# A GNN layer on eight cores: order of the front, filler products, and all gate products split in two parts

### Which function is being tuned?

```python
h = max(layernorm(x), 0)                      # (32, 256, 128)
c = relu(bn1(conv1d(h, conv1_w)))             # 1 tap
c = bn2(conv1d(c, conv2_w, pad=8))            # 17 taps
x_conv = relu(h + c)
s = h @ w_se.T + b_se                         # 3 numbers for each node
A = exp(-dist(s, s)) * adj
msg = relu(h @ w_msg.T + b_msg)
x_nmp = A @ msg
gi = concat([x_conv, x_nmp]) @ w_ih.T + b_ih
gh = h @ w_hh.T + b_hh
r, z = sigmoid(gi_r + gh_r), sigmoid(gi_z + gh_z)
n = tanh(gi_n + r * gh_n)
out = x + (1 - z) * n + z * h
```

### Which lines change?

- Front, TensorE: 9 filler products for 8; the message bias becomes a product over all 128 partitions (the rows of `brow` below the first are zero); 3 filler products after the statistics of both halves, 2 between the transposes of the halves; the first lot of messages stands between the two `conv1` products.
- Front, other engines: the statistics and moments of both halves come before the normalization of either; VectorE normalizes 3 tiles of each half and ScalarE 1 (before: 2 and 2); GpSimd makes `rstd` of both halves before the batch-norm scale; the bias row is loaded after the vectors.
- Loads: mask, gate weights and residual are issued once the first part of the tap weights is there.
- First convolution group: the pair products come first, then the feature transposes, then the own products.
- Gates: the convolution part is split as the others are, with a high part made by ScalarE and a low part by VectorE. For each piece all of R is made, then N, then Z. Both last pair products stand ahead of the gates of piece 1.
- Update: `(1 + z) h / 2 + res` is no longer made for each piece; VectorE makes `res + h` once and then `cand - h`, a product with `tz - 1` and the sum.

```diff
-WARM_UP = 8
+
+WARM_UP, KEEP_UP, BETWEEN = 9, 3, 2
 BANK = 512
...
+BY_DVE = (3, 3)
...
-        brow = sb("brow", [1, MSGW])
+        brow = sb("brow", [P, MSGW])
...
-        wg_hi, wg_lo = sb("wg_hi", [P, 2, 3 * P], f32r), sb("wg_lo", [P, 2, 3 * P], f32r)
+        wg_hi, wg_lo = sb("wg_hi", [P, 3, 3 * P], f32r), sb("wg_lo", [P, 3, 3 * P], f32r)
...
+            sp.wait_ge(s_w2a, 16)
             sp.dma_start(mask[:], mask_t).then_inc(s_mask, 16)
...
-            pool.wait_ge(var_c, 1)
-            pool.tensor_tensor(scale_c[:], tmp_c[:], minus_half[:, 0:2], ALU.pow).then_inc(pow_c, 1)
...
+            pool.wait_ge(var_c, 1)
+            pool.tensor_tensor(scale_c[:], tmp_c[:], minus_half[:, 0:2], ALU.pow).then_inc(pow_c, 1)
...
-            act.dma_start(brow[:], b_row).then_inc(s_row, 16)
             act.dma_start(vcol[:], vec_col).then_inc(s_vec, 16)
+            act.wait_ge(row_zero, 1)
+            act.dma_start(brow[0:1], b_row).then_inc(s_row, 16)
...
+            def conv_high(q):
+                act.wait_ge(xp_done, q + 1)
+                act.activation(piece(xc_hi, q), piece(xc, q), ACT.Relu).then_inc(xr_done, 1)
...
             norm_apply(0)
+            norm_apply(1)
             h_evac(0)
-            norm_apply(1)
             h_evac(1)
             act.wait_ge(bias_set, 1)
             conv1_evac(0)
+            se_evac(0)
             conv1_evac(1)
+            se_evac(1)
+            se_evac(2)
             for q in range(len(MSG_LOTS)):
-                act.wait_ge(ms_mm, q + 1)
-                at, v = msg_lot(q)
-                act.activation(se[:, at], v[:, :, P:P + 3], ACT.Copy).then_inc(se_act, 1)
-            for q in range(len(MSG_LOTS)):
-                at, v = msg_lot(q)
-                act.activation(msg[:, at], v[:, :, 0:P], ACT.Relu).then_inc(ms_act, 1)
-
-            own_evac(0)
+                msg_evac(q)
+
             act.wait_ge(ft_mm, 1)
             act.activation(feat_t[:].rearrange("p a k n -> p (a k n)"), bank[B_FEAT][:], ACT.Copy).then_inc(ft_act, 1)
+            own_evac(0)
             h_high(0)
             h_high(1)
             act.wait_ge(s_wg, 16)
-            act.activation(wg_hi[:], wg_sb[:, 0:2], ACT.Copy).then_inc(wgh_done, 1)
+            act.activation(wg_hi[:], wg_sb[:], ACT.Copy).then_inc(wgh_done, 1)
             for b in range(CORE_B):
                 affinity(b)
             own_evac(1)
+            conv_high(0)
             agg_evac(0)
             agg_evac(1)
             hidden_n(0)
             hidden_n(1)
             own_evac(2)
-            for q in range(len(PIECES)):
+            reset_tanh(0)
+            cand_tanh(0)
+            update_tanh(0)
+            conv_high(1)
+            conv_high(2)
+            for q in (1, 2):
                 reset_tanh(q)
+                cand_tanh(q)
                 update_tanh(q)
-                cand_tanh(q)
 
         @block.vector
...
+            def conv_low(q):
                 dve.wait_ge(xp_done, q + 1)
-                dve.tensor_scalar(piece(xc, q), piece(xc, q), 0.0, None, ALU.max).then_inc(xc_done, 1)
+                dve.wait_ge(xr_done, q + 1)
+                dve.scalar_tensor_tensor(piece(xc_lo, q), piece(xc, q), 0.0, piece(xc_hi, q).bitcast(f32), ALU.max,
+                                         ALU.subtract).then_inc(xc_done, 1)
...
+            def carried(k):
+                dve.tensor_tensor(xh[:, halves(k)], res[:, halves(k)], h[:, halves(k)], ALU.add).then_inc(xh_done, 1)
+
+            def step(q):
+                dve.wait_ge(cand_done, q + 1)
+                dve.tensor_tensor(piece(cand, q), piece(cand, q), piece(h, q), ALU.subtract).then_inc(di_done, 1)
 
             def update(q):
-                dve.wait_ge(cand_done, q + 1)
+                dve.wait_ge(di_done, q + 1)
                 dve.wait_ge(tz_act, q + 1)
                 dve.scalar_tensor_tensor(piece(cand, q), piece(tz, q), 1.0, piece(cand, q), ALU.subtract, ALU.mult)\
-                    .then_inc(nk_done, 1)
-                dve.wait_ge(nk_done, q + 1)
-                dve.wait_ge(zr_done, q + 1)
-                dve.scalar_tensor_tensor(packed(final[:, OUT_AT[q]], q), piece(cand, q), -0.5, piece(zr, q), ALU.mult, ALU.add)\
+                    .then_inc(up_done, 1)
+
+            def result(q):
+                dve.wait_ge(up_done, q + 1)
+                dve.wait_ge(xh_done, 1 + (q > 0))
+                dve.scalar_tensor_tensor(packed(final[:, OUT_AT[q]], q), piece(cand, q), -0.5, piece(xh, q), ALU.mult, ALU.add)\
                     .then_inc(y_done, 1)
...
             norm_moments(0)
+            norm_stats(1)
+            norm_moments(1)
+            norm_apply(0)
             dve.wait_ge(s_vec, 16)
             dve.tensor_scalar(tmp_c[:], vcol[:, V_V1:V_V2 + 1:4], EPS, None, ALU.add).then_inc(var_c, 1)
             dve.tensor_tensor(bias_c[:, 2:4], vcol[:, V_IR:V_IZ + 1], vcol[:, V_HR:V_HZ + 1], ALU.add).then_inc(gate_sum, 1)
-            norm_stats(1)
-            norm_apply(0)
-            norm_moments(1)
+            dve.tensor_copy(bias_c[:, 4:5], vcol[:, V_IN:V_IN + 1])
+            norm_apply(1)
...
+            dve.wait_ge(pad_set, 1)
+            dve.wait_ge(c1_act, 1)
+            quarter_differences(0, ROW1, ROW3)
...
-            dve.tensor_tensor(wg_lo[:], wg_sb[:, 0:2], wg_hi[:].bitcast(f32), ALU.subtract).then_inc(wgl_done, 1)
+            dve.tensor_tensor(wg_lo[:], wg_sb[:], wg_hi[:].bitcast(f32), ALU.subtract).then_inc(wgl_done, 1)
+            quarter_differences(2, dif_1[:, 1], dif_3[:, 0])
...
             residual(ODD)
+            conv_low(0)
             agg_low(0)
             agg_low(1)
             add_own(2)
+            dve.wait_ge(s_res, 16)
+            carried(0)
+            carried(1)
             reset(0)
             candidate(0)
+            step(0)
+            update(0)
             add_pair(1, PAIR[2][0])
-            carried(0)
-            update(0)
+            result(0)
+            conv_low(1)
             add_pair(2, PAIR[2][1])
+            conv_low(2)
             for q in (1, 2):
                 reset(q)
                 candidate(q)
-                carried(q)
+                step(q)
                 update(q)
+                result(q)
 
         @block.tensor
...
-                pe.matmul(o, ones[0:1], brow[:].unsqueeze(1).to_broadcast([1, nt, MSGW]), start=True, stop=False)
+                pe.matmul(o, ones[:], brow[:].unsqueeze(1).to_broadcast([P, nt, MSGW]), start=True, stop=False)
+
+            def keep_busy(n):
+                for _ in range(n):
+                    pe.matmul(bank[B_WARM][:, 0:P], ones[:], ones[:], start=True, stop=True)
...
-            def gates_before(q):
-                hid, ag = [piece(x, q) for x in (h_hi, h_lo)], [piece(x, q) for x in (agg_hi, agg_lo)]
-                for b, g in ((B_R[q], G_R), (B_Z[q], G_Z)):
-                    split_gate(gate_bank(b, q), g, HID, *hid, True, False)
-                    split_gate(gate_bank(b, q), g, AGG, *ag, False, False)
-                split_gate(gate_bank(B_IN[q], q), G_N, AGG, *ag, True, False)
-
-            def gates_after(q):
-                pe.wait_ge(xc_done, q + 1)
-                gate(B_R[q], q, G_R, CON, False, True).then_inc(r_mm, 1)
-                gate(B_IN[q], q, G_N, CON, False, True).then_inc(in_mm, 1)
-                gate(B_Z[q], q, G_Z, CON, False, True).then_inc(z_mm, 1)
+            def gate(o, g, q, srcs):
+                for n, src in enumerate(srcs):
+                    if src == CON:
+                        pe.wait_ge(xr_done, q + 1)
+                        pe.wait_ge(xc_done, q + 1)
+                    hi, lo = {HID: (h_hi, h_lo), AGG: (agg_hi, agg_lo), CON: (xc_hi, xc_lo)}[src]
+                    last = split_gate(gate_bank(o, q), g, src, piece(hi, q), piece(lo, q), n == 0, src == CON)
+                return last
+
+            def gates(q):
+                gate(B_R[q], G_R, q, (HID, AGG, CON)).then_inc(r_mm, 1)
+                gate(B_IN[q], G_N, q, (AGG, CON)).then_inc(in_mm, 1)
+                gate(B_Z[q], G_Z, q, (HID, AGG, CON)).then_inc(z_mm, 1)
 
             pe.wait_ge(ones_set, 1)
...
-            for _ in range(WARM_UP):
-                pe.matmul(bank[B_WARM][:, 0:P], ones[:], ones[:], start=True, stop=True)
+            keep_busy(WARM_UP)
             pe.wait_ge(s_row, 16)
             for q in range(len(MSG_LOTS)):
                 message_bias(q)
+            pe.wait_ge(st_done, 2)
+            keep_busy(KEEP_UP)
             pe.wait_ge(ident_set, 1)
             transpose_x(0)
+            keep_busy(BETWEEN)
             transpose_x(1)
             pe.wait_ge(s_w1, 16)
             conv1(0)
+            pe.wait_ge(s_wm, 16)
+            messages(0)
             conv1(1)
-            pe.wait_ge(s_wm, 16)
-            for q in range(len(MSG_LOTS)):
-                messages(q)
-
-            pe.wait_ge(c1_act, 1)
-            pe.wait_ge(s0123_done, 1)
```

(87 more changed lines are left out.)

### What does the profiler show before the change?

The page is one execution under the profiler, slowest core; times in us unless marked ns, Lnnn a source line. Parts: engine busy times, 40 slices in busy tenths (PEclk is TensorE's granted clock), DMA queues, the critical chain, the costliest instruction groups (busy, mean ns, idle before and its releaser), DMA issues.

```text
span 58.1 us, 694 instructions; the slowest of 8 cores (57.1 to 58.1 us)
## 1 busy us (share of the span) xinstructions
PE 51.6 (89%) x235; PEld 40.3 (69%) x235; DVE 33.0 (57%) x89; ACT 20.8 (36%) x40; POOL 4.1 (7%) x13
## 2 busy tenths in 40 slices
PE   2999996799999999999999999999999999998000
PEld 2996533634798888678888888887647998994000
DVE  1009665855498349599944744040044599896930
ACT  0810044645528594087100229330047100544500
POOL 4400826000000000000000000000000000000000
PEclk9999999999999999999999999999999999999995
DMA  0788899999630000000000000000000000400102
GB/s 0 163 255 158 238 265 279 333 308 328 244 129 14 0 0 11 0 6 0 0 0 0 0 0 0 0 0 0 0 0 0 0 0 11 181 0 31 59 3 87
DMA packets 1877, 4.51 MB, mean 78 GB/s; under 512 B 337, under 2 KB 850, under 8 KB 1746
## 3 DMA queue, kind: packets, MB, share of 16 engines
q1 hardware_dynamic: 1728, 4.46, 25.5%
q10 hardware_dynamic: 146, 0.01, 0.2%
HBM read 3.94 MB, written 0.52 MB: 77 GB/s over the span
## 4 chain that ended last, share of the span: by engine, by line
PE 73%; DVE 7%; DMA 6%; issue 3%; POOL 3%; POOLq 2%; ACT 1%; DVEq 0%
PE bank L542 30%; PE bank L550 7%; DMA xt<-x_tok 6%; PE bank L535 6%; PE bank L509 6%; PE bank L555 5%; PE bank L557 5%; PE bank L556 5%; PE bank L522 4%; PE bank L504 2%; PE bank L528 2%; POOLq L57 2%; POOL rstd L209 2%; DVE stats L316 2%; POOL scale_c L204 1%
## 5 line engine op out<-in xcount | busy, mean ns | idle before, releaser
L542 PE MATMUL bank<-quart,w_sb 128*128 128x256 f32 x52 | 11.9, 379 | 0.0
L542 PEld LDWEIGHTS bank<-quart,w_sb 128*128 128x128 f32 x52 | 9.7, 189 | 1.8 <-issue 0.5
L550 PE MATMUL bank<-xc,wg_sb 128*128 128x256 f32 (+1 forms) x18 | 5.7, 450 | 0.0
L264 ACT ACTIVATE tr<-bank,bias_c 128x256 f32<-128x256 f32 (+1 forms) x3 | 1.6, 545 | 9.4 <-PE bank L550 9.4
L574 PE MATMUL bank<-ones 128*128 128x128 f32 x16 | 3.8, 431 | 1.1 <-DVE ones L405 1.1
L542 PE MATMUL bank<-dif,w_sb 128*128 128x256 f32 x18 | 4.3, 385 | 0.0
L550 PEld LDWEIGHTS bank<-xc,wg_sb 128*128 128x128 f32 x18 | 3.3, 189 | 1.3 <-issue 1.0
L574 PEld LDWEIGHTS bank<-ones 128*128 128x128 f32 x16 | 3.5, 330 | 1.1 <-DVE ones L405 1.1
L377 DVE SCALAR_TENSOR_TENSOR tr<-tr,ghn 128x256 f32<-128x256 f32 (+1 forms) x3 | 1.5, 515 | 4.4 <-ACT tr L264 4.3
L517 PE MATMUL bank<-brow,ones 1*128 1x396 f32 (+1 forms) x6 | 3.9, 816 | 0.0
L542 PEld LDWEIGHTS bank<-dif,w_sb 128*128 128x128 f32 x18 | 3.3, 188 | 0.8 <-issue 0.3
(11 more groups left out here) (89 smaller groups left out, 87.4 us busy)
## 6 DMA issues: line engine op xcount, KB each, us to landing
mask<-mask_t SPq DMA_DIRECT2D x1, 1024.0 KB, 12.4
w_sb<-w SPq DMA_DIRECT2D x1, 576.0 KB, 8.3
wg_sb<-wg SPq DMA_DIRECT2D x1, 576.0 KB, 13.3
xt<-x_tok SPq DMA_DIRECT2D x2, 256.0 KB, 3.7
w_sb<-w SPq DMA_DIRECT2D x1, 512.0 KB, 9.1
res<-x_chan SPq DMA_DIRECT2D x1, 512.0 KB, 13.9
out<-final SPq DMA_DIRECT2D x1, 256.0 KB, 2.3
out<-final SPq DMA_DIRECT2D x2, 128.0 KB, 1.9
```

The lines of the kernel that those rows point to most:

```text
L542: last = pe.matmul(o, w2_sb[:, w], seq[:, :, t:t + QN], start=t == 0, stop=t == len(at) - 1)
L550: return pe.matmul(gate_bank(bank_, q), wg_sb[:, src, of], piece(xc, q), start=first, stop=last_)
```

### What were the times without the change?

| what | before |
| --- | --- |
| time, median of 3 runs | 60.15 us (60.13 to 60.48) |
| profiled execution, its own time | 59.88 us |
| its span on the slowest core (core 2) | 58.1 us |
| TensorE products, busy | 51.6 us (89%) |
| VectorE, busy | 33.0 us (57%) |
| ScalarE, busy | 20.8 us (36%) |
| GpSimd, busy | 4.1 us (7%) |
| loaded from HBM, written | 3.94 MB, 0.52 MB |
| mean granted TensorE clock, core 2; the other cores | 0.989; 0.924 to 0.979 |

### Faster or slower?

The edit saved 7.5% of the run time.

The changed kernel takes 55.77 us (median of 4, 55.43 to 56.71) against 60.14 us: ratio 0.9246, 95% interval 0.9156 to 0.9335. Timed again beside the last experiment, it took 55.43 us (6 runs) against 60.21, ratio 0.9256 (0.9192 to 0.9320). The medians take every execution of a job; the ratios leave out those in which one die ran longer at a lower granted clock (with the bias over one partition put back, one of 64.29 us) and those over 1.5% above the kernel's fastest.

A forecast was written before the change was run, and what follows sets the result against it. TensorE was taken to bound the kernel from 11.68 us until a ScalarE and VectorE tail. Front minus 3.3 us, gates minus 0.9 and last piece minus 0.8 sum to minus 5.0: 55.2 us, range 54.0 to 57.6.

The forecast's parts named there:

- Front minus 3.3 us: Up to the messages: `conv1` 1.6 us earlier, its pace minus 1.7, messages about 0.5, some 0.5 given back.
- Let it come up before `conv1`: TensorE at 1.2 of 2.4 GHz in `conv1`; full-height bias and fillers raise it: minus 1.7 us, messages about 0.5.
- If only the pace stays low: TensorE stays at the low pace in the front, nothing else goes wrong: 2.2 us more, 57.4 us.
- The fillers: Front, TensorE: with the full-height bias they let the clock come up before `conv1`, minus 1.7 us there.
- Gates minus 0.9 us: Nine convolution (CON) parts of the gates, each split into three short products in place of one f32 product: minus 0.9 us.
- tail minus 0.8: Last piece: R no longer waits for other gates, last Z leads only to a tanh and two VectorE steps: about 0.8 us.
- The slower way, 60.9 us: Pace stays low, fillers delay transposes, late gate weights hold ScalarE, masked products late: 60.9 us; slower by over 1% 0.04.

The follow-up runs named there:

- the last experiment: The changed kernel without the fillers behind the bias and between the transposes (3 and 2 products taken out): 55.24 us, ratio 0.9162 to the kernel before.

### Why was the prediction right?

**The main cause.** The change took 4.4 us from the slowest core, and most of it in the front: the first tap started at 14.00 us in place of 17.34. Two things made that, and they hang together. The order of the normalization (both moments first, the batch-norm scale last) starts `conv1` earlier; with the old order put back, the median of the core spans rose from 52.6 to 54.25 us. And TensorE no longer runs `conv1` at 1.2 GHz on any core: 1.91 us in place of 3.41. The runs bear out two conditions for that. One is the bias over all partitions: with one partition again the kernel took 58.24 us in place of 55.4 to 55.8. The other is the new order, probably by its short idle stretches: with the wide bias alone in the old kernel it took 59.47 against 60.35 us, and four of the eight profiled cores still lost their clock. The gates' part is 1.7 us on a core; with the old gates put back the kernel took 56.70 us.

**Front minus 3.3 us: the size came out, by terms that made up for each other.** Measured 3.34. The forecast added 1.6 (earlier start), 1.7 (`conv1`'s pace) and 0.5 (messages) and gave 0.5 back to waits on ScalarE and on the first pair products' operands. The start gave 1.39, `conv1` 1.50, the messages 0.44. The 0.5 did not come back: TensorE was busy without a break there. What stood in its place was the input, which reached the slowest core 0.48 us later than before (first statistics at 4.76 in place of 4.28 us). That the two are alike is luck. Counted from the arrival of the input the start gained 1.87 us, and the old order put back cost some 1.6.

**"Let it come up before `conv1`": right for the slowest core, one of two ways for the others.** The forecast read from the pace that TensorE ran at 1.2 GHz in `conv1`, though the record of the granted clock said 1.00, and expected the full-height bias to bring it up. On core 2, the slowest before, that is what the rows show: bias (3.88 us) and `conv1` (3.62 us) at half the pace. On five of the eight cores the clock was up by the bias (2.04 to 2.06 us for it) and fell afterwards, granted 0.79 and then 0.50 on core 0. The forecast took the clock for one state of the kernel; it is one for each core, and the slowest decides. In the 48 core profiles taken with the wide bias it took at most 3.03 us, so each core was up before its end; of 16 with the bias over one partition four needed 3.88 us. The Trainium skill's page "TensorE: Matmul & The Clock Gate", section "Part 1: The HAM clock gate", says that "the default state is throttled, and activity releases the throttle"; the trace agrees, with 0.23 us for a record of the fillers at the start (4.21 / 18) and 0.11 (0.67 / 6) behind the bias.

**"If only the pace stays low", 57.4 us: too small a price.** With the bias over one partition put back in the changed kernel, the slowest core was not up before 13 us, and the kernel took 58.24 us. The forecast charged `conv1` and messages alone; on that core bias, fillers and transposes ran at half the pace too, so that `conv1` began 2.7 us later.

**The fillers: wrongly given a share.** The forecast let the bias and the fillers together bring the clock up. With the fillers behind the bias and between the transposes taken out the kernel took 55.24 against 55.43 us, no difference beyond the intervals.

**Gates minus 0.9 us, tail minus 0.8: right.** The traces give 0.48 for piece 0 and 1.20 behind it, 1.68 in all. Each f32 product of a convolution part became three short ones (9 x 0.23 us for 2.58 in piece 0); in the last piece R is ready before N and Z are made, so that the chain behind it (a tanh, two VectorE steps, a tanh, three steps) starts 1.1 us sooner behind the first gate product (48.18 - 47.11 us against 52.63 - 50.42) and hides the other two gates.

**The slower way, 60.9 us, did not come.** It asked for a low pace and for gate weights that land late and hold ScalarE. The pace did not stay low, and the gate weights, issued 6 us later, took 7.5 us in place of 13.3 and landed at 17.6 us, 0.3 later than before, well ahead of ScalarE's use at 22.7. The likely reason is that fewer loads were under way: before, they were the eighth load of their queue within 3.3 us; after, they were issued 7 us behind the six ahead of the mask.

**The 0.6 us between 55.2 and 55.77.** The forecast had no term for the granted clock of 0.81 on one die around 18 to 21 us, 0.75 us on the slowest core. That and its later input (first tap 0.43 us behind core 2's) are the 1.2 us by which core 5's 53.9 us stand over core 2's 52.7. In a profiled execution without the dip the changed kernel took 54.74 us, 0.5 under the forecast. The median of that job was still 55.43 us, with slowest cores of 52.7 to 53.9 us; what made one core longer in its other executions is not traced. Not tried by themselves: the late mask, the pair products ahead of the own ones, 3 tiles for 2 on VectorE.

### What carries over to other kernels?

Where the time is that of the slowest of several cores, read the pace of TensorE's products on every core, not the page's one: a stretch at half the clock on one core costs as much as on all. To keep the clock through a front that waits for others, first shorten the waits and give the products that are there their full height; fillers come last, and with both of these done they were worth nothing. Making a gate's parts in the order in which the tail needs them was worth nearly as much as making them cheaper (an estimate from the traces, 0.7 against 1.0 us; the two were not put back one by one).

### What did the runs show of the hardware?

- With the bias over one partition, three of eight cores lost their clock with TensorE busy throughout or but for 0.08 us (core 0: granted 1.00, 0.68, 0.50 in three stretches of 2 us; the bias fills most of the first, fillers and transposes of full height the others). Four others with the same products kept it. One core that began such a bias at 1.2 GHz stayed there until 13 us. With the bias over all partitions none of 24 profiled cores with the same order and fillers did either.
- The record of the granted clock said 1.00 on cores that ran at half the pace (cores 2, 6 and 7 before: 3.88 us for the bias where others took 2.04). The distance of equal products is the safer witness.
- Cores of one execution differ: with the wide bias in the old kernel four kept the clock, after 0.5 to 0.9 us of idle time ahead of the first transposes, and four lost it, after 1.5 to 1.7 us. On core 2, which lost it, and core 7, which kept it, the input came at the same time (first statistics at 3.78 us); core 2 had come up sooner, was done with its bias sooner (1.94 against 2.52 us) and so idled longer.
- The four cores of one die ran at 0.81 from about 18 to 21 us in one traced execution. The Trainium skill's page "TensorE: Matmul & The Clock Gate", section "Seeing it yourself", tells of a peak-current limiter that takes a die to 13/16 (0.81) once three of its cores run dense products and "holds it while the load lasts". The figure agrees; here the clock was rising again at 21 to 22 us (0.87 on core 5) with TensorE as busy as before, and the other die, under the same load, was not taken down. In the execution that followed, cores 4 to 7 had mean granted clocks of 0.965 to 0.983 again, untraced. The measurement decides, and what set it off stays open.
